# Two DiT-like blocks on one core: another order of all steps, and unused products of the identity on TensorE in the first and last unit

## The chip, the cores and the metric

The kernel runs on one core of one Trainium2 chip. The metric is the device time of one execution in microseconds (us); several runs of a kernel are summed up by their median.

## The reference

The input is x of 4 x 512 x 128 in float32 (batch B = 4, N = 512 positions, D = 128), a condition vector of 128 per batch entry and a context of 32 x 96 per batch entry. Two blocks follow one another; both have 16 heads of 64. Cut to its core:

```
# layer 0, with adaLN norms, rotary embedding and biases
a = _adaln(x, cond, ln1_w, ...)
x = _attn(a, a, sa_wq, sa_wkv, sa_wo, sa_bo) + x             # self-attention with RoPE
a = _adaln(x, cond, ln1_w, ...)
x = _attn(a, _ln(context), ca_wq, ca_wkv, ca_wo, ca_bo) + x  # cross-attention with RoPE
f = _adaln(x, cond, ln2_w, ...)
x = gelu(f @ ff_w1 + ff_b1) @ ff_w2 + ff_b2 + x

# layer 1, no RoPE
x = _attn(_ada_ln(x, t, n1), same, q1, k1, v1, o1) + x
x = _attn(_ada_ln(x, t, n2), context, q2, k2, v2, o2) + x
a, gate = split(_ada_ln(x, t, n3) @ ff_w1 + ff_b1)
x = (a * gelu(gate)) @ ff_w2 + ff_b2 + x
```

## The kernel before

The work is cut into 8 units, one per layer and batch entry (unit 0 to 3 are layer 0, 4 to 7 layer 1), and each unit into 8 pairs of heads, so that there are 64 pairs g = 0 to 63. A float32 operand that needs accuracy is kept as two fp32r parts, a high one and a low one, and `three()` (L902 to L904) makes one projection of 128x512 as three products of high and low parts, all but the one of both low parts.

A pair goes through these kinds of steps. `q` and `k` project on TensorE; in layer 0 `rot_q` and `rot_k` apply the rotary embedding, with a multiply and a shuffle on VectorE (L1494, L1495) and a multiply and an add on GpSimd (L835, L837), except for the rotation of k(0), of which VectorE does all four (L1498, L1500); `hi` rounds to the high part on ScalarE (L1254), `lo` makes the low part on GpSimd in layer 0 and on VectorE in layer 1 (L1506). `sm` is the scores (L1023, four steps of a pair: sm(g,0) to sm(g,3)), `max` their row maxima on VectorE (L1518), `exp` the exponentials on ScalarE (L1270), `t` and `tc` the turns of the probabilities through TensorE (L1034) and the copy of these out of PSUM on ScalarE (L1280), `b`, `bs`, `bl` the part of the turn that goes through VectorE and DMA, `av` the weighing of the values (L1060), `r` and `rc` the reciprocals' turn, `o` the scaling of the result (L1537). Behind the eighth pair of a unit stands `out` (L1074).

A unit further has three norms, each of `norm` (statistics, L1439 and L1443), `root`, `normalise` (L1461), `turn` (four transposes of the normalised rows, L979), `shift` (L1471), `high` (L1235) and `low` (L1513: the product's second operand `h_lo`). The first feeds q, k and the values, the second the cross-attention (`cq`, `cs` its scores, `cmax`, `csub`, `cexp`, `csum`, `cnorm`, `turn_p`, `cout` at L1108), the third the feed-forward part (`gate`, `gelu` at L1317, `up`, `hid`, `fout` at L1124). Weights are split once (`whi`, `wlo`: L1394, L1397), and the context of a layer is normalised, turned (L924) and projected once (`ctxn`, `ctxt`, `kt`, `vt`, `krot`, `vw`, `kw`). gelu and exp need different tables on ScalarE, so each group of gelus stands between two table loads.

What sets the order is a list. `Plan` takes three tables of times, PAIR_TIMES (a pair's steps, by layer, repeated every PERIOD = 17), UNIT_TIMES (a unit's steps, by layer, repeated every 136) and ONCE_TIMES (steps that happen once), sorts all steps by them, and every engine does the steps that belong to it in this one order. The times in the tables are nothing but sorting keys. Between engines there are semaphores `S[...]`, whose counts come from the same list. PSUM tiles are rings: three banks `pj_bank` for projections and turns, two `s_pair` for scores, one `o_bank` for weighing, and in SBUF two `rot_b` for rotations; a step claims the next slot of its ring and waits until the step that had it before is through.

Of the kernel before, what the change touches and what calls it, by code (L numbers as in the profile page):

```python
# [15 lines left out]
UNITS = LAYERS * B  # L16
H, DH = 16, 64
J, CD = 32, 96
P = 128
# [57 lines left out]
def root_newton(dve, half_var, sq, y, step, n):  # L77
# [15 lines left out]
        "q": (-29.709,),  # L93
        "rot_q": (-25.631,),
        "hi_q": (-20.353,),
        "lo_q": (-17.601,),
        "k": (-23.296,),
        "rot_k": (-19.247,),
        "hi_k": (-16.33,),
        "lo_k": (-16.293,),  # L100
        "sm": (-10.055, 0.26),
        "max": (-5.394, -4.425, -0.914, -0.584),
        "exp": (-8.192, -7.147, -6.599, -5.67, -0.449, 0.247, 0.511, 0.59),
        "recip": (6.076,),
        "r": (7.073,),
        "rc": (6.955,),
        "t": (1.796, 2.235, 2.281, 3.875, 4.72, 4.99),
        "tc": (2.726, 2.963, 3.016, 3.501, 3.689, 4.988),
        "av": (17.679,),
        "o": (25.265,),  # L110
        "rd": (10.636,),
        "b": (2.446, 3.519, 4.854, 7.942),
        "bs": (1.317, 1.906),
        "bl": (3.94, 7.887),
    },
    False: {
        "q": (-17.356,),
        "hi_q": (-22.853,),
        "lo_q": (-16.836,),
        "k": (-16.943,),  # L120
        "hi_k": (-21.653,),
        "lo_k": (-16.86,),
        "sm": (-15.462, 0.282),
        "max": (-9.514, -8.313, -0.186, 0.037),
        "exp": (-11.817, -7.689, -6.907, -6.628, -1.666, -1.236, -0.848, -0.74),
        "recip": (5.414,),
        "r": (5.638,),
        "rc": (6.127,),
        "t": (2.255, 2.717, 2.814, 3.96, 4.33, 4.736),
        "tc": (1.48, 2.399, 3.001, 3.344, 3.953, 4.53),  # L130
        "av": (17.321,),
        "o": (28.435,),
        "rd": (15.325,),
        "b": (0.762, 2.265, 3.03, 5.022),
        "bs": (-0.039, 2.862),
        "bl": (4.484, 8.963),
# [4 lines left out]
        "norm0": (-42.255,),  # L141
        "root0": (-38.054, -37.092, -37.018, -36.648),
        "normalise0": (-33.069,),
        "turn0": (-32.832,),
        "shift0": (-30.264,),
        "high0": (-31.146,),
        "low0": (-29.947,),
        "v": (-1.707, 8.408, 8.972, 11.899, 14.273, 54.071, 65.362, 75.578),
        "bias0": (82.108,),
        "out": (140.916, 140.954, 140.973, 140.981),  # L150
        "res0": (145.577,),
        "norm1": (145.812,),
        "root1": (148.778, 149.646, 154.321, 155.496),
        "normalise1": (157.519,),
        "bias1": (158.453,),
        "turn1": (156.735,),
        "shift1": (160.845,),
        "high1": (156.661,),
        "low1": (162.093,),
        "load": (141.668,),  # L160
        "cq": (160, 161.351, 171.4, 171.858, 183.777, 185.624, 193.763, 200.52),
        "rot_cq": (165.429, 165.673, 175.65, 175.717, 186.056, 186.607, 197.592, 203.196),
        "cs": (171.304, 179.724, 192.208, 206.316),
        "turn_c": (175.022, 184.184, 196.948, 210.026),
        "cmax": (178.039, 194.841, 198.674, 211.351),
        "csub": (177.73, 194.798, 199.311, 207.534),
        "cexp": (182.431, 195.355, 204.045, 210.528),
        "csum": (194.535, 205.376, 206.294, 213.057),
        "cnorm": (192.636, 203.326, 208.695, 210.015),
        "turn_p": (195.969, 209.086, 214.003, 215.712),  # L170
        "cout": (215.501, 220.165, 220.9, 220.901),
        "res1": (220.011,),
        "norm2": (220.329,),
        "root2": (221.746, 222.391, 223.053, 223.165),
        "normalise2": (223.492,),
        "bias2": (236.412,),
        "turn2": (225.043,),
        "shift2": (227.486,),
        "high2": (225.455,),
        "low2": (229.636,),  # L180
        "gate": (228.714, 229.317, 229.344, 230.089),
        "gelu": (228.18, 228.34, 228.341, 228.67),
        "fout": (250.179, 251.591, 253.471, 254.266),
        "res2": (256.79,),
    },
    False: {
        "norm0": (-40.419,),
        "root0": (-38.851, -35.849, -34.191, -29.52),
        "normalise0": (-28.692,),
        "turn0": (-30.307,),  # L190
        "shift0": (-27.561,),
        "high0": (-29.799,),
        "low0": (-25.932,),
        "v": (-8.542, -7.925, -4.268, 3.153, 22.149, 39.078, 75.356, 75.663),
        "bias0": (45.999,),
        "out": (140.937, 146.793, 149.65, 151.088),
        "res0": (149.896,),
        "norm1": (151.968,),
        "root1": (152.025, 154.382, 154.744, 157.402),
        "normalise1": (158.406,),  # L200
        "bias1": (194.747,),
        "turn1": (156.591,),
        "shift1": (160.221,),
        "high1": (156.558,),
        "low1": (160.584,),
        "cs": (159.602, 169.805, 181.688, 182.522),
        "turn_c": (163.261, 166.782, 183.6, 185.138),
        "cmax": (164.24, 169.805, 184.473, 189.241),
        "csub": (143.987, 148.417, 208.576, 216.796),
        "cexp": (164.524, 169.582, 183.249, 186.695),  # L210
        "csum": (170.626, 178.952, 189.627, 193.142),
        "cnorm": (165.082, 182.491, 238.061, 240.692),
        "turn_p": (182.097, 183.905, 197.225, 197.244),
        "cout": (192.018, 193.075, 199.573, 201.14),
        "res1": (199.566,),
        "norm2": (200.415,),
        "root2": (204.966, 207.828, 209.263, 209.501),
        "normalise2": (210.594,),
        "bias2": (249.116,),
        "turn2": (209.549,),  # L220
        "shift2": (212.033,),
        "high2": (209.555,),
        "low2": (212.588,),
        "gate": (212.849, 213.115, 218.151, 222.509),
        "gelu": (212.881, 213.269, 215.284, 222.109),
        "up": (216.686, 217.942, 221.704, 223.7),
        "hid": (217.611, 219.03, 227.097, 227.233),
        "fout": (226.197, 226.263, 227.252, 231.244),
        "res2": (234.343,),
    },  # L230
}
ONCE_TIMES = {
    ("ada", 0): (-321.136,),
    ("vecs", 0): (-33.149,),
    ("whi",): (
        -295.744, -227.112, -205.835, -46.754, -29.428, -28.449, -10.909, 15.406, 39.117, 436.817, 459.722,
        483.638, 511.408, 518.021, 523.524, 589.363, 654.507),
    ("wlo",): (
        -31.839, -31.075, -30.467, -28.553, -19.95, 2.406, 5.76, 30.073, 49.818, 460.775, 479.339, 510.731,
        524.587, 538.623, 538.937, 598.515, 660.233),  # L240
# [1485 lines left out]
```

## Time and profile before

| | |
|---|---|
| median of 3 runs | 1151.75 us (1148.79 to 1152.27) |
| the profiled execution, its own time | 1150.12 us |
| its span in the profile | 1148.3 us |
| busy: TensorE (PE) | 1056.4 us, 92% |
| busy: VectorE (DVE) | 872.3 us, 76% |
| busy: ScalarE (ACT) | 775.9 us, 68% |
| busy: GpSimd (POOL) | 427.7 us, 37% |
| mean granted clock of TensorE | 0.98 of full |

The span is what the trace covers; 1.8 us of the execution's time lie around it. PE's weight loads (PEld) overlap its products and are not counted in its share. A clock of 1.00 stands for 2.4 GHz and 0.5 for 1.2 GHz. In a row of the timeline the number ahead of the engine is how long the group took from its first start to its last end, `x4` is the count of its instructions, and the brackets tell how long the engine was idle before it and what ended that.

### The profile page before, as it was taken

How to read it: one execution, taken by the hardware profiler on the slowest of the kernel's cores; microseconds unless marked ns; L12 is line 12 of the kernel's file. 1: busy time of each engine (PE TensorE's matmuls, PEld its weight loads, DVE VectorE, ACT ScalarE, POOL GpSimd, SP SyncE). 2: the span in 40 equal slices, each digit the busy share in tenths (PEclk: the TensorE clock that was granted, in tenths of full speed). 3: DMA queues.
4: the chain of work that ended last, by engine and by line, in shares of the span. 5: the costliest groups of instructions: out<-in, count | busy, mean ns of one | idle time of the engine just before them, and what ended most of it. 6: DMA issues, size and time to landing. Idle time of an engine off the chain costs nothing.

```text
span 1148.3 us, 20404 instructions
## 1 busy us (share of the span) xinstructions
PE 1056.4 (92%) x6398; PEld 684.3 (60%) x6398; DVE 872.3 (76%) x1881; ACT 775.9 (68%) x1827; POOL 427.7 (37%) x352
## 2 busy tenths in 40 slices
PE   3999999998999999998999989999999999999855
PEld 2666675565755666545665646765666666666454
DVE  7776859997599976999768976687749776786454
ACT  2787756667667676677766767678767787679501
POOL 2755437974389644896106400030002100120021
PEclk9999999999999999999999999999999999999976
DMA  7255443332322322223433394332323333233400
GB/s 202 69 143 162 148 129 111 93 84 69 96 67 74 94 80 77 77 77 97 104 93 109 103 137 135 86 104 63 103 76 102 93 80 97 65 94 76 118 1 9
DMA packets 140746, 108.99 MB, mean 95 GB/s; under 512 B 31456, under 2 KB 110176, under 8 KB 140640
## 3 DMA queue, kind: packets, MB, share of 16 engines
q1 hardware_dynamic: 139920, 106.39, 34.9%
q10 hardware_dynamic: 720, 1.31, 0.4%
q8 instruction: 52, 0.85, 0.3%
q14 instruction: 54, 0.44, 0.1%
HBM read 67.53 MB, written 40.11 MB: 94 GB/s over the span
## 4 chain that ended last, share of the span: by engine, by line
PE 61%; DVE 15%; POOL 12%; ACT 6%; issue 4%; DMA 1%; DVEq 0%; SPq 0%; ACTq 0%
PE o_bank L1060 14%; PE s_pair L1023 13%; PE pj_bank L1034 9%; PE pj_bank L902 5%; POOL rot_b L835 5%; PE pj_bank L1074 4%; PE pj_bank L903 4%; PE pj_bank L904 4%; DVE negmax L1518 4%; POOL cqT L837 3%; PE pj_bank L1108 3%; PE pj_bank L1124 3%; POOL rot_a L837 2%; ACT probs_a L1270 2%; ACT probsT L1280 2%
## 5 line engine op out<-in xcount | busy, mean ns | idle before, releaser
L1518 DVE TENSOR_REDUCE negmax<-s_pair 128x2 f32<-128x1024 f32 x256 | 303.1, 1213 | 82.3 <-PE s_pair L1023 81.7
L1280 ACT COPY probsT<-pj_bank 128x512 f32<-128x512 f32 x384 | 202.6, 600 | 132.4 <-PE pj_bank L1034 132.0
L1060 PE MATMUL o_bank<-probsT,v_sb 128*64 128x512 f32 x1024 | 238.3, 605 | 0.2 <-DMA probsT<-turned_s 0.2
L1270 ACT ACTIVATE probs_b<-s_pair,negmax 128x512 f32<-128x512 f32 x256 | 172.9, 688 | 66.8 <-DVE negmax L1518 66.4
L835 POOL TENSOR_TENSOR rot_b<-rot_b,rope_cs 128x512 f32<-128x512 f32 x95 | 124.8, 1314 | 162.8 <-DVE rot_b L1495 162.8
L1270 ACT ACTIVATE probs_a<-s_pair,negmax 128x512 f32<-128x512 f32 x256 | 174.2, 687 | 13.7 <-DVE negmax L1518 12.3
L859 POOL TENSOR_TENSOR c_probs<-c_probs,c_negmax 128x512 f32<-128x512 f32 x32 | 33.6, 1049 | 344.6 <-DVE c_negmax L1565 344.6
L1034 PE MATMUL pj_bank<-ident,probs_a 128*128 128x128 f32 x768 | 155.2, 284 | 4.6 <-DVE rot_b L1495 1.8
L1060 PEld LDWEIGHTS o_bank<-probsT,v_sb 128*64 128x64 f32 x1024 | 68.8, 138 | 137.2 <-issue 135.6
L1034 PE MATMUL pj_bank<-ident,probs_b 128*128 128x128 f32 x768 | 146.6, 273 | 0.0
L1023 PE MATMUL s_pair<-k_hi,q_hi 64*128 64x512 f32 x512 | 120.9, 461 | 22.7 <-ACT probs_a L1270 21.9
L1034 PEld LDWEIGHTS pj_bank<-ident,probs_a 128*128 128x128 f32 x768 | 87.9, 140 | 59.2 <-ACT probs_b L1270 22.3
L1023 PE MATMUL s_pair<-k_lo,q_hi 64*128 64x512 f32 x512 | 104.8, 397 | 0.0
L1023 PE MATMUL s_pair<-k_hi,q_lo 64*128 64x512 f32 x512 | 104.4, 396 | 0.0
L1023 PEld LDWEIGHTS s_pair<-k_hi,q_hi 64*128 64x128 f32 x512 | 49.5, 185 | 90.4 <-ACT probs_a L1270 44.5
L1034 PEld LDWEIGHTS pj_bank<-ident,probs_b 128*128 128x128 f32 x768 | 95.9, 141 | 0.0
L837 POOL TENSOR_TENSOR rot_a<-rot_a,rot_b 128x512 f32<-128x512 f32 x63 | 80.5, 1278 | 4.9
L1495 DVE STREAM_SHUFFLE rot_b<-pj_bank 128x512 f32<-128x512 f32 x96 | 70.6, 736 | 0.0
L826 POOL TENSOR_TENSOR x_new<-x_new,bias_rows 128x512 f32<-128x512 f32 x16 | 20.5, 1279 | 118.2 <-DVE h_f L1461 118.2
L1494 DVE TENSOR_TENSOR rot_a<-pj_bank,rope_cs 128x512 f32<-128x512 f32 x64 | 43.9, 685 | 26.9 <-PE pj_bank L904 25.3
L1552 DVE STREAM_TRANSPOSE turned_b<-probs_b 128x256 f32<-128x256 f32 x128 | 52.1, 417 | 10.3 <-ACT probs_b L1270 10.1
L1023 PEld LDWEIGHTS s_pair<-k_lo,q_hi 64*128 64x128 f32 x512 | 50.5, 188 | 11.2
(182 smaller groups left out, 1954.1 us busy)
## 6 DMA issues: line engine op xcount, KB each, us to landing
turned_s<-turned_b SPq DMA_DIRECT2D x512, 64.0 KB, 1.8
probsT<-turned_s SPq DMA_DIRECT2D x128, 256.0 KB, 2.7
r_sb<-r_s SPq DMA_DIRECT2D x128, 128.0 KB, 3.0
stage<-w SPq DMA_DIRECT2D x11, 256.0 KB, 3.1
vw_s<-x_new SPq DMA_DIRECT2D x8, 256.0 KB, 2.8
vw<-vw_s SPq DMA_DIRECT2D x32, 64.0 KB, 2.3
x_sb<-x SPq DMA_DIRECT2D x4, 256.0 KB, 3.2
probs_a<-w ACTq DMA_DIRECT2D x4, 256.0 KB, 5.4
```

What stands on the lines that cost most here:

```text
L835: pool.tensor_tensor(swapped, swapped, rope_cs[:, 1, :], ALU.mult).then_inc(S["sin_mul"], 1)
L837: pool.tensor_tensor(out, out, swapped, ALU.add).then_inc(S["rope_add"], 1)
L902: pe.matmul(out, a_hi, b_hi, start=True, stop=False)
L903: pe.matmul(out, a_lo, b_hi, start=False, stop=False)
L1023: ins = pe.matmul(out[:, head, :], q[half(head), c, ts], k[half(head), c, :], start=(n == 0), stop=(n == 2))
L1034: ins = pe.transpose(pj("t", g, i)[:, t * P:(t + 1) * P], prob_rows(g, t)[:, head, kt * P:(kt + 1) * P], ident[:, :])
L1060: ins = pe.matmul(o_bank[half(head), :], v_sb[:, kt, h * DH:(h + 1) * DH], probsT[:, kt, head, :], start=(kt == 0), stop=(kt == KT - 1))
L1270: act.activation(prob_rows(g, t)[:, head, :], scores("sm", g, t)[:, head, :], ACT.Exp, bias=negmax[:, g % 2, t, head:head + 1], accum_out= ...
L1280: act.copy(by_block(probsT[:, i // 2, i % 2, :]), pj("t", g, i).rearrange("p (t b n) -> p t b n", t=QT, n=BLK)).then_inc(S["pt_made"], 1)
L1495: dve.stream_shuffle(b2, bank_, SWAP).then_inc(S["rope_mul"], 1)
L1518: dve.tensor_reduce(negmax[:, g % 2, t, :], scores("sm", g, t)[:, :, :], AX_X, ALU.max, negate=True).then_inc(S["max_made"], 1)
L1552: dve.transpose(out.rearrange("p c (t n) -> p t c n", n=BLK), rows[:, :, (KT - 1) * P:].rearrange("p t (c n) -> p t c n", n=BLK)).then_inc ...
```

## The change

All numbers of the three tables are replaced, so that the steps of each kind stand elsewhere among the others; the steps are the same. PERIOD, the rings, the engines and the helpers stay. One entry of the tables, as an example (of layer 0):

```diff
 PAIR_TIMES = {
     True: {
-        "q": (-29.709,),
-        "rot_q": (-25.631,),
+        "q": (-31.143,),
+        "rot_q": (-27.873,),
...
```

Beside that TensorE gets products of the 128x128 identity with itself into `o_bank`, whose result nothing reads. At the end of the program (the last unit, u = 7) they wait for `o` of the last pair, which is the last reader of `o_bank`; at the start (pair 0) nothing has been put there yet.

```diff
+            def keep_busy(n):
+
+                for _ in range(n):
+                    pe.matmul(o_bank[:, 0:P], ident[:, :], ident[:, :], start=True, stop=True)
+
+            def keep_busy_at_end(u, n):
+
+                if u == UNITS - 1:
+                    pe.wait_ge(S["o_made"], at("o_made", "o", UNITS * PAIRS - 1))
+                    keep_busy(n)
+
             def turn_context(li, i):
+                if not li:
+                    keep_busy(45)
...
             def turn_norm(u, n):
 
+                if n:
+                    keep_busy_at_end(u, 20)
                 claim("turn", u, n)
...
                 norm = {"q": 0, "k": 0, "cq": 1, "f": 2}[name]
+                if step == ("q", 0):
+                    keep_busy(15)
+                if step == first_hidden:
+                    keep_busy_at_end(u, 12)
                 pe.wait_ge(*norm_lows(u, norm))
...
             def cross_scores(u, i):
...
+                if i == 0:
+                    keep_busy_at_end(u, 12)
                 claim("cs", u, i)
...
             def cross_out(u, i):
 
                 li, b = layer(u)
+                keep_busy_at_end(u, 12)
                 pe.wait_ge(S["c_made"], at("c_made", "turn_p", u, i))
```

Three places of the order follow. The first is TensorE's queue at the start of the program, before (L914: products of the condition; L979: turn of the first norm; L902 to L904: q(0), k(0) and q(1); L924: turn of the context):

```order
L914 MATMUL pj_bank<-condT,turned_b 128x4 x4
L979 MATMUL pj_bank<-ident,h_f 128x128 x4
L902 MATMUL pj_bank<-h_hi,q_w_hi 128x512
L903 MATMUL pj_bank<-h_hi,q_w_lo 128x512
L904 MATMUL pj_bank<-h_lo,q_w_hi 128x512
L902 MATMUL pj_bank<-h_hi,k_w_hi 128x512
L903 MATMUL pj_bank<-h_hi,k_w_lo 128x512
L904 MATMUL pj_bank<-h_lo,k_w_hi 128x512
L902 MATMUL pj_bank<-h_hi,q_w_hi 128x512
```

and the same place after (L922 are the added products):

```order
L915 MATMUL pj_bank<-condT,turned_b 128x4 x4
L995 MATMUL pj_bank<-ident,h_f 128x128 x4
L922 MATMUL o_bank<-ident 128x128 x15
L903 MATMUL pj_bank<-h_hi,q_w_hi 128x512
L904 MATMUL pj_bank<-h_hi,q_w_lo 128x512
L905 MATMUL pj_bank<-h_lo,q_w_hi 128x512
L903 MATMUL pj_bank<-h_hi,k_w_hi 128x512
L904 MATMUL pj_bank<-h_hi,k_w_lo 128x512
L905 MATMUL pj_bank<-h_lo,k_w_hi 128x512
L922 MATMUL o_bank<-ident 128x128 x45
L938 MATMUL pj_bank<-ident,h_f 96x128
L903 MATMUL pj_bank<-h_hi,q_w_hi 128x512
```

15 products stand ahead of q(0) and 45 behind k(0), and q(1) moves behind the turn of the context. On VectorE at the same place the low part of the first weight (`q_w_lo`) now stands ahead of the first norm's statistics, and that of the second (`k_w_lo`) ahead of its root.

The second place is TensorE in a unit of layer 0, between the feed-forward hidden products of unit 0 and the weighing of pair 13; `h_f` in the row of L979 is the normalised input of the next unit. Before:

```order
L902 MATMUL pj_bank<-h_hi,k_w_hi 128x512
L903 MATMUL pj_bank<-h_hi,k_w_lo 128x512
L904 MATMUL pj_bank<-h_lo,k_w_hi 128x512
L1023 MATMUL s_pair<-k_hi,q_hi 128x512 x2
L1023 MATMUL s_pair<-k_hi,q_lo 128x512 x2
L1023 MATMUL s_pair<-k_lo,q_hi 128x512 x2
L1023 MATMUL s_pair<-k_hi,q_hi 128x512 x2
L1023 MATMUL s_pair<-k_hi,q_lo 128x512 x2
L1023 MATMUL s_pair<-k_lo,q_hi 128x512 x2
L1060 MATMUL o_bank<-probsT,v_sb 64x512 x8
L979 MATMUL pj_bank<-ident,h_f 128x128 x4
```

and after:

```order
L903 MATMUL pj_bank<-h_hi,k_w_hi 128x512
L904 MATMUL pj_bank<-h_hi,k_w_lo 128x512
L905 MATMUL pj_bank<-h_lo,k_w_hi 128x512
L995 MATMUL pj_bank<-ident,h_f 128x128 x4
L1043 MATMUL s_pair<-k_hi,q_hi 128x512 x2
L1043 MATMUL s_pair<-k_hi,q_lo 128x512 x2
L1043 MATMUL s_pair<-k_lo,q_hi 128x512 x2
L1043 MATMUL s_pair<-k_hi,q_hi 128x512 x2
L1043 MATMUL s_pair<-k_hi,q_lo 128x512 x2
L1043 MATMUL s_pair<-k_lo,q_hi 128x512 x2
L1080 MATMUL o_bank<-probsT,v_sb 64x512 x8
```

The turn of the next unit's first norm moves from behind the weighing to ahead of the scores sm(14,2).

The third place is TensorE at the end of the program, from the last cross scores to the first hidden product of the last unit. Before:

```order
L904 MATMUL pj_bank<-h_lo,kw_hi 128x512
L1108 MATMUL pj_bank<-vw,c_probsT 128x128 x8
L1108 MATMUL pj_bank<-vw,cqT 128x128 x8
L979 MATMUL pj_bank<-ident,h_f 128x128 x4
L902 MATMUL pj_bank<-h_hi,cq_w_hi 128x512
```

and after:

```order
L905 MATMUL pj_bank<-h_lo,kw_hi 128x512
L922 MATMUL o_bank<-ident 128x128 x12
L1131 MATMUL pj_bank<-vw,c_probsT 128x128 x4
L922 MATMUL o_bank<-ident 128x128 x12
L1131 MATMUL pj_bank<-vw,c_probsT 128x128 x4
L922 MATMUL o_bank<-ident 128x128 x12
L1131 MATMUL pj_bank<-vw,cqT 128x128 x4
L922 MATMUL o_bank<-ident 128x128 x12
L1131 MATMUL pj_bank<-vw,cqT 128x128 x4
L922 MATMUL o_bank<-ident 128x128 x20
L995 MATMUL pj_bank<-ident,h_f 128x128 x4
L922 MATMUL o_bank<-ident 128x128 x12
```

A group of products stands ahead of each of the four cross outputs, of the turn of the third norm and of the first hidden product; the same goes for the turn of the second norm (20) and the first cross scores (12), just ahead of this place.

## Rows read from the trace of the kernel before

**Rows 1.** Page, busy time, share of the span and instructions by engine.

```profile
PE 1056.4 (92%) x6398; PEld 684.3 (60%) x6398; DVE 872.3 (76%) x1881; ACT 775.9 (68%) x1827; POOL 427.7 (37%) x352
```

**Rows 2.** Windows: stretch, length, busy (count) of PE PEld DVE ACT POOL, clock, DMA share, GB/s.

```profile
161.30:302.30 141.00, 131.06 (x787) 82.29 (x786) 116.78 (x254) 94.26 (x223) 93.53 (x75) 0.99 0.34 91
...
847.10:974.00 126.90, 123.98 (x770) 80.62 (x770) 94.84 (x201) 96.31 (x226) 12.15 (x11) 1.00 0.33 88
...
1090.10:1148.30 58.20, 32.72 (x172) 28.25 (x172) 29.17 (x83) 7.79 (x11) 10.87 (x10) 0.73 0.02 5
```

**Rows 3.** Timeline of PE at the start: start, duration, instruction, idle time before it.

```profile
15.39 0.79 PE L902 MATMUL pj_bank<-h_hi,q_w_hi 128*128 128x512 f32 x1 [3.43 <-DVE h_lo L1513]
...
18.97 0.63 PE L904 MATMUL pj_bank<-h_lo,q_w_hi 128*128 128x512 f32 x1
...
27.21 0.80 PE L1023 MATMUL s_pair<-k_hi,q_hi 64*128 64x512 f32 x2 [0.24 <-DVE k_lo L1506]
...
31.74 0.39 PE L903 MATMUL pj_bank<-v_w_hi,h_lo 128*128 128x512 f32 x1
```

**Rows 4.** Timeline of DVE at the start.

```profile
18.91 0.68 DVE L1494 TENSOR_TENSOR rot_a<-pj_bank,rope_cs 128x512 f32<-128x512 f32 x1
...
20.28 1.74 DVE L1498 TENSOR_TENSOR rot_b<-rot_b,rope_cs 128x512 f32<-128x512 f32 x1
...
26.38 0.68 DVE L1506 TENSOR_TENSOR k_lo<-rot_a,k_hi 128x512 fp32r<-128x512 f32 x1
...
34.19 2.35 DVE L1518 TENSOR_REDUCE negmax<-s_pair 128x2 f32<-128x1024 f32 x2 [1.15 <-PE s_pair L1023]
```

**Rows 5.** Timeline of PE: cross outputs of unit 0 and of the last unit.

```profile
238.89 1.95 PE L1108 MATMUL pj_bank<-vw,c_probsT 128*128 128x128 f32 x16
...
1114.99 3.78 PE L1108 MATMUL pj_bank<-vw,c_probsT 128*128 128x128 f32 x16 [3.49 <-DVE c_probsT L1580]
```

**Rows 6.** Timeline of PE in a unit of layer 0, where it waits.

```profile
224.71 0.50 PE L1023 MATMUL s_pair<-k_hi,q_hi 64*128 64x512 f32 x2 [0.83 <-ACT probs_a L1270]
...
262.30 0.49 PE L1023 MATMUL s_pair<-k_hi,q_hi 64*128 64x512 f32 x2 [2.85 <-ACT probs_a L1270]
...
265.21 4.52 PE L1060 MATMUL o_bank<-probsT,v_sb 128*64 128x512 f32 x16
...
272.68 0.50 PE L902 MATMUL pj_bank<-h_hi,q_w_hi 128*128 128x512 f32 x1 [0.36 <-DVE h_lo L1513]
```

**Rows 7.** POOL's dense stretch: windows row, and the timeline of its ends.

```profile
185.75:235.15 49.40, 45.30 (x251) 25.27 (x248) 45.19 (x85) 31.96 (x79) 48.30 (x40) 1.00 0.33 86
...
185.75 1.62 POOL L835 TENSOR_TENSOR rot_b<-rot_b,rope_cs 128x512 f32<-128x512 f32 x1 [2.16 <-DVE rot_b L1495]
...
235.47 0.50 PE L1023 MATMUL s_pair<-k_hi,q_hi 64*128 64x512 f32 x2
...
325.29 0.67 DVE L1494 TENSOR_TENSOR rot_a<-pj_bank,rope_cs 128x512 f32<-128x512 f32 x1
```

**Rows 8.** Timeline of ACT, the exp table's load behind the gelus.

```profile
259.50 1.28 ACT L1270 ACT_TABLE_LOAD   x1
```

**Rows 9.** Timeline of PE in a unit of layer 1, its largest wait.

```profile
947.74 0.50 PE L902 MATMUL pj_bank<-h_hi,q_w_hi 128*128 128x512 f32 x1 [1.23 <-DVE h_lo L1513]
```

**Rows 10.** Timeline of PE at the end of the program.

```profile
1103.61 1.15 PE L979 MATMUL pj_bank<-ident,h_f 128*128 128x128 f32 x4 [4.47 <-DVE h_f L1461]
1107.14 0.76 PE L902 MATMUL pj_bank<-h_hi,kw_hi 128*128 128x512 f32 x1 [2.37 <-DVE h_lo L1513]
...
1121.68 3.78 PE L1108 MATMUL pj_bank<-vw,cqT 128*128 128x128 f32 x16 [2.91 <-DVE cqT L1580]
1130.33 1.15 PE L979 MATMUL pj_bank<-ident,h_f 128*128 128x128 f32 x4 [4.86 <-DVE h_f L1461]
1133.76 0.79 PE L902 MATMUL pj_bank<-h_hi,cq_w_hi 128*128 128x512 f32 x1 [2.28 <-DVE h_lo L1513]
...
1141.10 1.95 PE L1124 MATMUL pj_bank<-f,cqT 128*128 128x128 f32 x16
```

More of the change, by code:

```diff
@@ L92 @@
     True: {
-        "q": (-29.709,),
-        "rot_q": (-25.631,),
[L95 to L114, printed above, removed]
+        "q": (-31.143,),
+        "rot_q": (-27.873,),
+        "hi_q": (-18.718,),
+        "lo_q": (-20.014,),
+        "k": (-21,),
+        "rot_k": (-21.72,),
+        "hi_k": (-15.7,),
+        "lo_k": (-16.469,),
+        "sm": (-13.544, -0.003),
+        "max": (-9.644, -8.475, -1.267, -0.309),
@@ L119 @@
[L119 to L136, printed above, removed]
+        "q": (-17.357,),
+        "hi_q": (-19.901,),
+        "lo_q": (-16.664,),
+        "k": (-18.203,),
+        "hi_k": (-20.871,),
+        "lo_k": (-17.282,),
+        "sm": (-15.143, -0.027),
+        "max": (-10.837, -9.458, -0.448, 0.078),
+        "exp": (-11.985, -7.871, -5.729, -4.659, -2.112, -0.364, -0.109, -0.002),
+        "recip": (5.192,),
+        "r": (6.693,),
@@ L177 @@
[L177 to L184, printed above, removed]
+        "norm0": (-44.642,),
+        "root0": (-41.439, -40.853, -39.84, -39.538),
+        "normalise0": (-39.538,),
+        "turn0": (-34.548,),
+        "shift0": (-35.983,),
+        "high0": (-36.702,),
@@ new lines @@
+        "low0": (-33.517,),
+        "v": (-0.699, 7.584, 13.79, 13.875, 33.54, 48.367, 64.366, 76.376),
+        "bias0": (77.903,),
+        "out": (141.552, 141.743, 141.945, 142.888),
+        "res0": (145.332,),
+        "norm1": (147.385,),
+        "root1": (148.321, 154.603, 155.028, 156.28),
+        "normalise1": (157.202,),
+        "bias1": (156.766,),
+        "turn1": (155.547,),
+        "shift1": (158.713,),
+        "high1": (156.103,),
+        "low1": (159.812,),
+        "load": (142.869,),
@@ L185 @@
+        "gelu": (226.262, 226.324, 226.429, 226.671),
+        "fout": (242.345, 248.329, 249.257, 253.374),
+        "res2": (251.518,),
     },
     False: {
[L187 to L195, printed above, removed]
@@ L220 @@
[L220 to L229, printed above, removed]
+        "norm0": (-44.062,),
+        "root0": (-43.451, -42.611, -41.437, -40.089),
@@ L230 @@
+        "hid": (217.298, 217.319, 228.822, 230.553),
+        "fout": (230.017, 233.604, 235.911, 236.081),
+        "res2": (235.505,),
     },
@@ L274 @@
+    ("kwld",): (627.301,),
 }
@@ L885, in _ @@
             pe.wait_ge(id_made, 2)
+            first_hidden = next(s for s in plan.steps if s[0] in ("gate", "up") and s[1] == UNITS - 1)
             def claim(*step):
```

219 lines of the change are left out of this document (118 added, 101 removed).

## The prediction

> **What bounds the kernel now.** I began with the page's busy shares: TensorE is busy for 1056 of the 1148.3 us [rows 1], so 92 us are all that better filling of TensorE can give back. The second view is the table by stretch [rows 2]. A unit of layer 1 (847 to 974) leaves TensorE 2.9 us idle, a unit of layer 0 (161 to 302) 9.9, and the end behind the last attention pair (1090 to 1148) 25.5 at a mean granted clock of 0.73. The third is the engine's own order of time at the start [rows 3]: TensorE does the projections of pair 0 with a pitch of 0.43 us (the 0.63 at 18.97 is of that kind), waits until 27.21 for k_lo, and is down to 0.23 only from 31.74 on; the clock column says 1.00 there, the durations say the low level, 1.2 GHz. From about 40 us TensorE is dense. So three places count: the start, the waits of the layer-0 units, and the end.
>
> **Price of an identity product.** One is an fp32 128x128x128 product, two records on TensorE, as in L1108. Sixteen such records lasted 1.95 us at the high clock and 3.78 at the low one [rows 5]; less about 0.17 of pipeline at the end that is 0.112 and 0.224 a record. So 15 products cost 3.4 or 6.7 us, 45 cost 10.1 or 20.2, 20 cost 4.5 or 9.0, 12 cost 2.7 or 5.4. They are waited for only by what stands behind them on TensorE, but there always.
>
> **The start.** VectorE now does the first weight's low part ahead of the norm. Weight low parts last 0.68, and rotations of pair 0 wait in the same queue [rows 4]. That low part and a second one in front of the roots make the first norm later by what doesn't fit VectorE's waits, so that the turn of the norm ends at 12.6 instead of 12.0. There the 15 products begin. The first q needs h_lo, which I put at 16.3 (15.39 before [rows 3]). How soon does the clock rise? In this trace 2.7 us after 1107.14, 3.6 after 1133.76 and 4.0 after 27.21, while 4.2 us of work from 15.39 did not raise it. I take 4.0: by 16.6 some 18 records are done, the other 12 take 1.4, and q starts at 18.0. That is 1.7 us of products in front of ready work. q and k then take 1.4 instead of 2.9, so k ends at 19.4 (18.3 before). On VectorE the rotation of q, a low part and the rotation of k follow: k's begins at 20.8 instead of 18.91, k_lo ends 1.9 later than its 27.06 [rows 4]. The 45 products run 10.1 us from 19.4 to 29.5 and end 0.5 behind k_lo; the turned context and the second q, 1.0, are behind them, so the first scores start at 30.5 (27.21). They are quicker, 1.5 instead of 2.9, but the rotation of q(1) now follows q(1) and holds max(0,0). Through two maxima (2.35) and a rotation (1.35) max(0,3) ends about 1.6 later than its 36.54 [rows 4], and the scores of pair 1 start 1.6 later too, since POOL now does 3.1 us of the context keys ahead of lo_k(1). The values of the context (1.05 on TensorE) are done by then instead of behind it, so **+0.6**. With the clock up after 2.7 us it is 0, with all 15 products at the low clock +2.0.
>
> A look beside that sum: the multiply at 20.28 on VectorE lasted 1.74 where its kind takes 0.68, with POOL at work [rows 4]. The Trainium skill, "SBUF — State Buffer" (SBUF: two separate sides), says that a VectorE instruction with two SBUF inputs and a GpSimd one that reads SBUF shut each other out for a whole instruction. By that rule the low part that now stands right behind the rotation of q could wait out POOL's multiply, 1.6 in [rows 7], and the start would be about +1.5 instead of +0.6.
>
> **The layer-0 units.** Three times (units 0 to 2) the same new order applies. The waits show at 224.71 (0.83), 262.30 (2.85) and 272.68 (0.36) [rows 6].
>
> The first lies in a stretch that POOL bounds, which is why I don't count it. From 185.75 POOL has 48.3 of 49.4 us filled with 40 instructions, up to lo_k(13) at 235.1, and the scores of pair 13 start at 235.47 [rows 7]. The new order has the same POOL instructions between rot_q(11) and lo_k(13), so TensorE can fill its holes there and still meet pair 13 no earlier. What can move is the stretch's start and its 0.3 us of slack. The start: out (64 records, 7.2) moves behind the scores sm(17,0) and sm(17,1), which gives VectorE the maxima of pair 17 during out, and one values product (0.7) leaves the place in front of sm(17,2). My walk has q(19) end at 323.0 instead of 324.5, but the rotation on VectorE, behind the same norm, shift and divide, at 324.5 instead of 325.29 [rows 7]: 0.8. With the slack 1.1 a unit.
>
> The hole at 262.30 stays: ScalarE loads the table for gelu, does four, and loads the exp table back at 259.50 before exp(14,0) [rows 8]; nothing of that is moved, and sm(14,2) waits for exp(14,1). But the turn of the next unit's norm, four transposes, now stands in front of sm(14,2) instead of behind the next weighing. The root ends near 261.1 and normalise near 262.3, so the turn ends at 262.6 and costs sm(14,2) 0.3, hidden by exp(14,3) at 263.4. It takes 0.5 us of work out of the dense part and removes the 0.36 at 272.68, where q waited for h_lo. That is 0.9. Together 2.0 a unit, **-6.0** for three, between 0 (POOL's stretch gets a gap: in my walk csub(0,2) has 2.3 us to spare) and -8.
>
> **Layer 1.** Every pair now has k ahead of q, and lo_k between the two last maxima, so the last exps come some 0.5 later; weighing (3.6 us) stands between, so it costs nothing. The wait of 1.23 at 947.74, q of the next unit for h_lo [rows 9], goes: turn of the next norm is now some 10 us earlier, behind fout. Twice, -2.4; the same turn at the change of layers gives -0.5. Against that, gate(u,2) now holds its bank until a gelu behind exp(g,7), with 1.28 of table load [rows 8]; t(g,1) would wait 0.4 to 0.8, three times: +1.8. Net **-1.1**, between -4 and +2.
>
> **The end.** The order is the same but for gates and ups that alternate; the products decide. Behind out TensorE idled 4.47 us (to 1103.61) and 2.37 (to 1107.14) [rows 10]. 20 products last 4.5, so the turn starts as before, at the high clock; it ends at 1104.5, and 12 products reach to 1107.2. The first cross scores then take 0.75 instead of 1.65, so VectorE, POOL and ScalarE's chain is 0.8 earlier, and the first cross output is ready at 1114.2 instead of 1114.99 [rows 5]. Before it TensorE rests from 1112.7. The groups of 12 between the four outputs cost: the third starts at 1121.4 (1121.68 before [rows 10], though ready at 1120.9), and 0.9 + 2.7 + 0.9 later, at 1125.9, the fourth ends; before, 1125.46. So +0.45 here. The next 20 fit the 4.86 of 1130.33, the next 12 end 0.6 later than 1133.76. The 24 products of gate and up last 5.6 instead of the 7.34 up to 1141.10 [rows 10]. Sum: +0.6 - 1.7 = **-1.1**, -2 at best; if the clock falls in the rest before the first output, the groups there add 2.0: +0.9.
>
> **Rivals.** A: the order gives nothing in the end: the layer-0 places are POOL's and ScalarE's (for it: [rows 7, 8]; against: the moved turn is work out of a dense stretch). Then +0.6 - 0 - 1.1 - 1.1, 1.6 us less than now. B, slower: the products do not raise or hold the clock. At the start 15 take 6.7, q and k 2.6, 45 take 20.2, and the first scores come at 43.7: +14.7 behind the catch-up above. At the end each 20 overruns its wait by 4.5, each 12 by 3.0, and three groups between outputs cost 5.4 each: +31. With the order that is +39, 1190 us; it decides as soon as a quarter of it is paid. Against it: fp32 records of the same shape run at 0.112 in every dense unit. C: the turn in the hole at 262 keeps the clock up. Behind the hole the weighing from 265.21 took 4.52 [rows 6], where I count 3.65 for its kind elsewhere, and the six score products ahead of it lost another 0.6: 1.5 a unit, -4.5 more, 1139.6. Against it: the rest from 259.4 to the turn stays, and four transposes fill 0.5 us of it; I give C little.
>
> **The numbers.** The sum is +0.6 - 6.0 - 1.1 - 1.1 = -7.6 on the profiled execution's 1150.1 us, 1142.5. That execution lay 1.6 below the median of the three runs, 1151.75, so I predict 1144. Chances: forecast 0.60, A 0.22 (1150.1 as a median), B 0.13, C 0.05. About 0.3%, 3.5 us, is what can be told from no change. The forecast's slow end (start +2, end +0.9, half the order) reaches 1151, so 0.03 of it counts as no change: faster 0.62, same 0.25, slower 0.13. The range leaves out B and the very ends: 1138 (layer 0 at -8, layer 1 at -4, end -2) to 1153.
>
> **What would show it.** Right: the first scores near 30.5 us and dense work from about 41; the turn between k and sm(14,2) in the hole; the wait of 1.23 gone; clock 1.00 from 1104 to the end, with the cross outputs done about 0.4 later and the gates 1.7 shorter. Wrong: identity records at 0.224 at the end, a gap on POOL between 186 and 235, a start that is not later, or new waits of TensorE in the layer-1 units beyond 1 us.

## The result, and the profile after

The changed kernel takes 1145.67 us (median of 5 runs, 1145.21 to 1145.94) against 1149.29 us before (median of 5 runs beside it): a ratio of 0.9961 with a 95% interval of 0.9945 to 0.9976. A second group on another chip gave 0.9950 (0.9937 to 0.9963). So it is faster by about 0.4%, where the prediction had 1144 us, 0.7% below its 1151.75 (the median of the first three of these runs of the kernel before). The profiled execution took 1145.67 us, 4.45 less than that of before; its span is 1143.9 us.

First the page's busy shares of the changed kernel, which answer to [rows 1]:

```profile
PE 1087.7 (95%) x6742; PEld 717.8 (63%) x6742; DVE 873.7 (76%) x1881; ACT 768.3 (67%) x1821; POOL 428.3 (37%) x352
```

The 344 instructions more on PE are the 172 identity products, two records each. So PE's busy time says nothing here: 31 us more of it, and 4.4 us less of time. The windows, which answer to [rows 2] (a unit of layer 0, a unit of layer 1, the end):

```profile
305.20:445.20 140.00, 131.76 (x788) 82.96 (x786) 116.78 (x254) 93.85 (x224) 93.62 (x75) 0.99 0.29 79
...
845.40:970.70 125.30, 123.15 (x770) 80.42 (x769) 95.53 (x201) 94.20 (x224) 12.12 (x11) 1.00 0.34 90
...
1086.00:1143.90 57.90, 51.08 (x398) 47.32 (x396) 29.23 (x83) 7.80 (x11) 10.87 (x10) 1.00 0.03 8
```

PE's idle time falls from 9.9 to 8.2 us in a unit of layer 0 and from 2.9 to 2.1 in one of layer 1, and the end has the full clock. Then the start, by the timeline of PE ([rows 3] before):

```profile
12.30 4.44 PE L922 MATMUL o_bank<-ident 128*128 128x128 f32 x30
16.50 0.48 PE L903 MATMUL pj_bank<-h_hi,q_w_hi 128*128 128x512 f32 x1
...
17.97 10.21 PE L922 MATMUL o_bank<-ident 128*128 128x128 f32 x90
...
28.92 0.50 PE L1043 MATMUL s_pair<-k_hi,q_hi 64*128 64x512 f32 x2
...
42.79 0.50 PE L1043 MATMUL s_pair<-k_hi,q_hi 64*128 64x512 f32 x2 [0.27 <-POOL k_lo L853]
```

The 30 records of the first 15 products last 4.44 us, which at 0.224 and 0.112 a record is, as an estimate, some 8 at the low clock and 22 at the high one; q follows at the high clock. The scores of pair 1 start at 42.79, 0.7 later than before.

The next fence is the timeline of GpSimd's dense stretch and its end, in order of time ([rows 7] before):

```profile
186.50 1.63 POOL L835 TENSOR_TENSOR rot_b<-rot_b,rope_cs 128x512 f32<-128x512 f32 x1 [2.02 <-DVE rot_b L1518]
...
234.17 0.62 ACT L1277 CAST k_hi<-rot_a 128x512 fp32r<-128x512 f32 x1 [1.30 <-POOL rot_a L837]
234.69 2.04 ACT L1303 COPY probsT<-pj_bank 128x512 f32<-128x512 f32 x4
...
235.27 1.28 POOL L853 TENSOR_TENSOR k_lo<-rot_a,k_hi 128x512 fp32r<-128x512 f32 x1
...
235.33 0.44 PE L1054 MATMUL pj_bank<-ident,probs_a 128*128 128x128 f32 x2 [1.55 <-ACT probsT L1303]
...
235.91 0.60 PE L903 MATMUL pj_bank<-h_hi,q_w_hi 128*128 128x512 f32 x1
...
239.00 0.73 PE L1043 MATMUL s_pair<-k_hi,q_hi 64*128 64x512 f32 x2
```

Here is a wait that the kernel before does not have. ScalarE stands at hi_k(13), which waits for GpSimd's rotation; the copies of pair 12's turned probabilities are queued behind it, and TensorE waits 1.55 us for one of them. GpSimd's k_lo(13) ends at 236.55, but the scores of pair 13 start at 239.00, 2.45 later (0.35 before), since the products from 235.91 to 239 ran at the low clock (pitch 0.43).

The hole and layer 1, by the timeline of PE ([rows 6, 9] before):

```profile
265.19 1.01 PE L995 MATMUL pj_bank<-ident,h_f 128*128 128x128 f32 x4 [2.19 <-DVE h_f L1484]
...
268.75 4.37 PE L1080 MATMUL o_bank<-probsT,v_sb 128*64 128x512 f32 x16
...
910.87 0.50 PE L903 MATMUL pj_bank<-h_hi,cq_w_hi 128*128 128x512 f32 x1 [0.49 <-DVE h_lo L1536]
...
913.86 0.48 PE L903 MATMUL pj_bank<-h_hi,cq_w_hi 128*128 128x512 f32 x1 [0.62 <-ACT c_probsT L1340]
```

The turn stands in the hole, but the weighing behind it still takes 4.37 us. In layer 1 the wait of 1.23 is gone, and two of 0.49 and 0.62 at the hidden products have come. Last the end, by the timeline of PE ([rows 5, 10] before):

```profile
1095.54 4.63 PE L922 MATMUL o_bank<-ident 128*128 128x128 f32 x40
1100.17 1.01 PE L995 MATMUL pj_bank<-ident,h_f 128*128 128x128 f32 x4
...
1110.78 1.16 PE L1131 MATMUL pj_bank<-vw,c_probsT 128*128 128x128 f32 x8 [1.47 <-DVE c_probsT L1603]
...
1118.03 1.06 PE L1131 MATMUL pj_bank<-vw,cqT 128*128 128x128 f32 x8
1118.92 2.84 PE L922 MATMUL o_bank<-ident 128*128 128x128 f32 x24
1121.60 1.06 PE L1131 MATMUL pj_bank<-vw,cqT 128*128 128x128 f32 x8
1122.49 4.63 PE L922 MATMUL o_bank<-ident 128*128 128x128 f32 x40
1127.53 1.00 PE L995 MATMUL pj_bank<-ident,h_f 128*128 128x128 f32 x4 [0.40 <-DVE h_f L1484]
...
1130.97 0.48 PE L903 MATMUL pj_bank<-h_hi,cq_w_hi 128*128 128x512 f32 x1
...
1136.65 1.95 PE L1147 MATMUL pj_bank<-f,cqT 128*128 128x128 f32 x16
```

The identity products run at 0.112 a record there, and gate and up take 5.68 us (1130.97 to 1136.65) instead of 7.34.

Where did the 4.45 us come from? I cut the trace at the scaling `o` of the last pair of each unit (pairs 7, 15, 23, 31, 39, 63) and at the end of VectorE's last instruction:

| from, to | before, us | changed | difference |
|---|---|---|---|
| start to o(7) | 158.50 | 159.44 | +0.94 |
| o(7) to o(31): three layer-0 periods | 423.91 | 424.21 | +0.30 |
| o(31) to o(39): change of layers | 135.97 | 135.68 | -0.29 |
| o(39) to o(63): three layer-1 periods | 372.61 | 368.21 | -4.40 |
| o(63) to the end | 54.57 | 53.57 | -1.00 |

The same cuts in four more traces with this order (the changed kernel again, the order alone, one group, no start products; all below) give -0.9 to -2.5 for the three layer-0 periods and -3.7 to -4.4 for those of layer 1. So the +0.30 is the bad end of what varies from execution to execution. The first and the last row vary as much: in the second trace of the changed kernel they are +2.10 and +0.64.

### The profile page after: what moved, and what is told of

The parts are those of the page before. It is cut to its first block, busy times and chain, and to the rows that moved or that the text cites. A ratio compares the mean times of both kernels' runs of the same rounds, so it can differ in the third digit from the quotient of the medians.

```text
span 1143.9 us, 21086 instructions
## 1 busy us (share of the span) xinstructions
PE 1087.7 (95%) x6742; PEld 717.8 (63%) x6742; DVE 873.7 (76%) x1881; ACT 768.3 (67%) x1821; POOL 428.3 (37%) x352
## 4 chain that ended last, share of the span: by engine, by line
PE 66%; DVE 13%; POOL 11%; ACT 4%; issue 4%; DMA 1%; SPq 1%; DVEq 0%; ACTq 0%
PE o_bank L1080 15%; PE s_pair L1043 13%; PE pj_bank L1054 11%; PE pj_bank L1094 4%; PE pj_bank L903 4%; POOL rot_b L835 4%; PE pj_bank L904 3%; PE pj_bank L905 3%; DVE negmax L1541 3%; PE o_bank L922 3%; PE pj_bank L1131 3%; PE pj_bank L1147 3%; POOL cqT L837 2%; POOL rot_a L837 2%; ACT probsT L1303 2%
## 5 line engine op out<-in xcount | busy, mean ns | idle before, releaser
L1303 ACT COPY probsT<-pj_bank 128x512 f32<-128x512 f32 x384 | 199.7, 604 | 88.3 <-PE pj_bank L1054 87.7
L1575 DVE STREAM_TRANSPOSE turned_b<-probs_a 128x256 f32<-128x256 f32 x128 | 53.3, 428 | 54.2 <-ACT probs_a L1293 54.1
```

The lines of the kernel that those rows point to most:

```text
L1303: act.copy(by_block(probsT[:, i // 2, i % 2, :]), pj("t", g, i).rearrange("p (t b n) -> p t b n", t=QT, n=BLK)).then_inc(S["pt_made"], 1)
L1575: dve.transpose(out.rearrange("p c (t n) -> p t c n", n=BLK), rows[:, :, (KT - 1) * P:].rearrange("p t (c n) -> p t c n", n=BLK)).then_inc ...
```

## The experiments

My theory after the result: the order carries the gain, in layer 1; in layer 0 it loses at the new wait what it gains elsewhere (the run on ScalarE's queue below speaks against this part); the products give 1 us at the end. The rival: the products carry the gain. Ratios are against the kernel before on the same chip, with 95% intervals; edits are against the changed kernel unless said otherwise.

**The order alone.** All calls of `keep_busy` and `keep_busy_at_end` are taken out.

> The new order with every identity product taken out. My theory (the order carries the gain, nearly all of it in layer 1; the products give 1 us at the end and change the start by less than 0.5): 1 to 1.5 us slower than the changed kernel, 2 to 2.6 us faster than before; the clock falls again behind out, and gate and up take 7.3 us. Rival (the products carry the gain, the order nothing): within 0.5 us of before.

Measured: 1147.37 us, ratio 0.9971 (0.9959 to 0.9982). The order alone has most of the gain, so the rival falls. From o(63) to the end it takes 54.78 us, 1.2 more than with the products, and its cross outputs are at the low clock as before:

```profile
1110.50 3.78 PE L1120 MATMUL pj_bank<-vw,c_probsT 128*128 128x128 f32 x16 [3.27 <-DVE c_probsT L1592]
```

**The products alone.** The tables of before, with all products.

> The identity products with the tables of before. My theory: the end gains 1 us, the start 0 to 0.5, nothing else moves: 1 to 1.5 us faster than before. Rival (the products carry the gain): 3.5 us faster than before.

Measured: 1151.22 us, ratio 1.0008 (0.9995 to 1.0021): no gain in the runs. Its trace has the two terms, 0.4 us at the start and 1.0 behind o(63), but the change of layers was 0.8 longer, and the last weighing waited longer for the tile that is turned by DMA:

```profile
1088.98 1.07 PE L1080 MATMUL o_bank<-probsT,v_sb 128*64 128x512 f32 x2 [0.87 <-DMA probsT<-turned_s]
```

(0.15 at the same place before). So 1.4 us show in the stages' rows and not in the median. My expectation, 1 to 1.5 us in the time, was missed.

**ScalarE's queue.** Only the place of hi_k(13), (21) and (29) changes:

```diff
+                if name == "hi_k" and g < B * PAIRS and g % PAIRS == 5:
+                    times = (-15.1,)
```

> The changed kernel, with hi_k of pair 5 of each layer-0 unit moved on ScalarE behind two copies of turned probabilities (of pair 4). My theory (TensorE's new wait of 1.55 us near 235, 377 and 517 us is ScalarE's queue: hi_k waits for GpSimd's rotation and holds the copies): the wait goes, the scores of pair 13 start at about 236.8 instead of 239.0, behind lo_k at 236.55, those of pairs 21 and 29 about 0.8 to 1 us earlier each; 3 to 4 us faster than the changed kernel, 1142. Rival (GpSimd bounds the stretch either way, or the copies are late for another reason): pair 13 still near 239, time within 0.5 us of the changed kernel.

Measured: 1143.37 us, ratio 0.9935 (0.9922 to 0.9949). The wait goes, as the timeline of PE shows, and the scores follow k_lo by 0.1 us at all three places:

```profile
376.53 0.44 PE L1056 MATMUL pj_bank<-ident,probs_a 128*128 128x128 f32 x2 [0.42 <-ACT probsT L1305]
...
377.87 0.50 PE L1045 MATMUL s_pair<-k_hi,q_hi 64*128 64x512 f32 x2 [0.20 <-POOL k_lo L855]
```

But the layer-0 periods hardly change: 139.83 and 142.12 us for o(15) to o(31) against 139.76 and 142.22 in the changed kernel's second trace. The scores of pair 21 come 1.0 us earlier behind the start of the stretch, and the next stretch starts 1.0 us later behind them (90.1 against 89.1). At the turn in the hole 0.3 us of the 1.0 are left (26.7 us behind k_lo(21) against 27.1), 57 us behind it nothing. So the 3 to 4 us that I expected do not stand in the rows: what ScalarE's queue costs is 1.1 us of TensorE's time, which is given back within half a unit, plus the clock, where it falls. The medians, taken beside the kernel before, put this kernel 1.7 to 3.0 us ahead of the changed one (0.9935 against 0.9950 and 0.9961), with intervals that overlap.

**One group at the cross outputs.**

```diff
-                keep_busy_at_end(u, 12)
+                keep_busy_at_end(u, 12 if i == 0 else 0)
```

> The changed kernel without the three groups of 12 between the cross outputs of the last unit; the one ahead of the first stays. My theory (the three groups are waited for, and without them the clock is low for a few us): the fourth output ends 1 to 2.5 us earlier than its 1122.5, the 20 products behind it run partly at the low clock and give up to 1 us of it back: 0.5 to 1.5 us faster than the changed kernel. Rival (the groups keep the clock up for all that follows): outputs, turn and gates at the low clock, 1 to 2 us slower than the changed kernel.

Measured: 1142.95 us, ratio 0.9928 (0.9915 to 0.9940). Behind o(63) it takes 52.32 us instead of 53.57, -1.25 as expected; the timeline of PE:

```profile
1109.52 1.13 PE L1131 MATMUL pj_bank<-vw,c_probsT 128*128 128x128 f32 x8 [0.35 <-DVE c_probsT L1603]
1114.80 3.75 PE L1131 MATMUL pj_bank<-vw,cqT 128*128 128x128 f32 x16 [4.15 <-DVE cqT L1603]
1118.34 5.74 PE L922 MATMUL o_bank<-ident 128*128 128x128 f32 x40
1123.92 0.60 PE L995 MATMUL pj_bank<-ident,h_f 128*128 128x128 f32 x4
```

Without groups the clock falls in the wait of 4.15, the third and fourth output and the first of the 20 products are slow, and still the outputs end earlier. So the three groups cost more than they give. The rest of the distance between the two profiled executions is the layer-0 part: 421.45 us for the three periods instead of 424.21.

**The changed kernel again, and no start products.** The second has no 15 and no 45.

> The changed kernel once more, beside the others of this group. If its trace's low clock at 236 to 239 us (unit 0) belongs to the order, it is there again; my theory is that it belongs to that execution alone, since the order without products and the kernel with one group have the same wait there at the full clock: the scores of pair 13 then start near 237.4, and units 0, 1 and 2 each take 0.6 to 1.1 us less than before. Time: 3.6 to 4.5 us faster than before.

> The changed kernel without the 15 and the 45 products at the start. My theory: the first scores come earlier than 28.9 but run at the low clock, and by pair 6 the kernel is 0.3 to 0.7 us behind the changed one (0.66 in the run of the order alone): within 1 us of the changed kernel. Rival (the products at the start are waited for and cost more than the clock gives): 1 us faster than the changed kernel.

Measured: 0.9950 (0.9937 to 0.9963) and 0.9963 (0.9949 to 0.9977); the difference of the two is too small for these runs. In the second trace of the changed kernel the scores of pair 13 follow k_lo by 1.09 us, not 2.45: the wait of 1.55 belongs to the order, the low clock behind it to that execution. Its three layer-0 periods are 0.5, 0.7 and 0.6 us shorter than before, at the low end of the 0.6 to 1.1 that I expected. But it is the slowest of its group, since the clock fell at another place, behind the wait ahead of `out` of the last unit, which takes 9.04 us there and 7.41 in the first trace; the timeline of PE, first trace and second:

```profile
1088.29 7.41 PE L1094 MATMUL s_pair<-wo,oT 128*128 128x128 f32 x64 [1.43 <-DVE oT L1560]
...
1087.99 9.04 PE L1094 MATMUL s_pair<-wo,oT 128*128 128x128 f32 x64 [1.79 <-DVE oT L1560]
```

Without start products the first scores start at 28.99 at the low clock and o(7) comes at 161.29, against 159.44 and 160.60 with them; but the order alone, also without them, has 160.10. So what the start products are worth is not shown.

**Products in the hole.** Nine more, ahead of a first norm's turn; they wait for `o` of pair 4 of the unit that is running there.

```diff
                 if n:
                     keep_busy_at_end(u, 20)
+                elif 1 <= u < 4:
+                    pe.wait_ge(S["o_made"], at("o_made", "o", PAIRS * u - 4))
+                    keep_busy(9)
```

> The changed kernel with 9 more identity products in the hole of units 0 to 2, ahead of the moved turn (they wait for o of pair 12, which is done by then). Theory (what is left in the hole is the clock that falls in its 2.2 us of idle time and stays low for about 4 us of work): turn, scores and weighing behind the hole at the full clock, 1.3 to 1.7 us less a unit, 4 to 5 us faster than the changed kernel. Rival (the hole's price is ScalarE's table load, or the stretch behind it is bound by GpSimd): the clock stays up but pair 15 or the next dense stretch starts when it did, less than 1.5 us in all.

The edit put them ahead of the turns at 127, 265 and 405 us: the hole in pairs 8 to 15 belongs to the turn of unit 2, and the turn at 127 is in a dense place. Measured: 1148.45 us, ratio 0.9982 (0.9972 to 0.9993), slower than the changed kernel beside it. In its trace the two holes give 1.2 and 1.1 us (from the scores of pairs 13 and 21 to the next stretch, beside the second trace of the changed kernel), and the second scores of pair 6 are 1.5 later behind the turn at 127. So neither theory came true. That trace is of its fastest execution; why the others were up to 5 us slower stays open.

**The same with other groups at the end.** `keep_busy_at_end(u, (18, 0, 19, 0)[i])` at the cross outputs.

> The kernel with the 9 products in the hole and with groups of 18, 0, 19 and 0 instead of four times 12 ahead of the cross outputs of the last unit. Expected at the end: the fourth output 2.5 to 2.9 us earlier behind out than in the changed kernel (26.95 us there), at the full clock, and nothing given back: with 4 to 5 us of the hole 6.5 to 8 us faster than the changed kernel. Rival (the clock falls between the outputs without their groups): 1.3 us at the end, as with one group.

Measured: 1144.83 us, ratio 0.9948 (0.9935 to 0.9961); 3.6 us faster than the kernel without the new groups, but only 0.3 faster than the changed kernel, where I expected 6.5 to 8: the holes' gain does not show in the time, and in its trace the clock fell behind the wait of 1.55 at two of three places. From o(63) to the end 50.91 us instead of 53.57: -2.66, as expected, at the full clock. The timeline of PE:

```profile
1114.53 1.13 PE L1134 MATMUL pj_bank<-vw,c_probsT 128*128 128x128 f32 x8 [0.35 <-DVE c_probsT L1606]
1115.49 4.41 PE L922 MATMUL o_bank<-ident 128*128 128x128 f32 x38
1119.73 1.13 PE L1134 MATMUL pj_bank<-vw,cqT 128*128 128x128 f32 x8
1121.11 1.13 PE L1134 MATMUL pj_bank<-vw,cqT 128*128 128x128 f32 x8 [0.24 <-DVE cqT L1606]
```

The 19 products fill the wait between the pairs of outputs, and nothing stands in front of an output that is ready.

**Products in the right holes, and with the other edits.** `2 <= u <= 4` in place of `1 <= u < 4`: the turns at 265, 405 and 545. Then this with hi_k moved and the groups 18, 0, 19, 0; and these two without the holes.

> The changed kernel with 9 more products ahead of the turns at 265, 405 and 545 us (in the run before this they stood ahead of the turns at 127, 265 and 405: the first of these is a dense place and cost 1.5 us there, while the two others each gave 1.1 to 1.2). Theory (what the hole still costs is the clock behind it): 3.3 to 3.6 us faster than the changed kernel. Rival (the rest of the loss of the run before, 3 us in the median against 0.9 the other way in its trace, comes from the products themselves): not faster than the changed kernel.

> Three edits together: hi_k of pair 5 behind two copies, 9 products in the three holes, groups of 18, 0, 19, 0 at the cross outputs. Theory (each removes a cost of its own: the wait of 1.55 with the clock that sometimes falls behind it, 3.4 us of the holes, 2.7 of the end): 7 to 9 us faster than the changed kernel, 1137. Rival (the stretches of GpSimd take the gain of the first two): 3 to 4 us faster than the changed kernel.

> hi_k and the groups of 18, 0, 19, 0, without products in the holes. Theory: 2.7 us of the end and 0.5 to 1.5 of hi_k, 3 to 4 us faster than the changed kernel; the difference to the kernel with all three is what the holes' products are worth. Rival: as fast as the kernel with all three (the products in the holes are worth nothing).

Measured: 0.9936 (0.9924 to 0.9948), 0.9893 (0.9878 to 0.9907) and 0.9924 (0.9912 to 0.9937), that is 1144.25, 1138.97 and 1142.42 us beside 1151.26 before. The kernel with all three beats the one without the holes by 3.45 us. Beside the changed kernel (0.9950 and 0.9961 in their groups) the holes alone are 1.6 to 2.9 us faster, where I expected 3.3 to 3.6, and their intervals overlap; all three are 6.6 to 7.8 faster, where I expected 7 to 9. The timeline of PE of the kernel with all three, at the end of the stretch and in the hole:

```profile
236.06 0.50 PE L1048 MATMUL s_pair<-k_hi,q_hi 64*128 64x512 f32 x2 [0.20 <-POOL k_lo L855]
...
260.32 2.17 PE L924 MATMUL o_bank<-ident 128*128 128x128 f32 x18
262.69 1.01 PE L1000 MATMUL pj_bank<-ident,h_f 128*128 128x128 f32 x4 [0.21 <-DVE h_f L1489]
...
265.56 3.65 PE L1085 MATMUL o_bank<-probsT,v_sb 128*64 128x512 f32 x16
```

The weighing takes 3.65 us, not 4.37 or 4.52. The period o(15) to o(23) is 138.36 us, against 139.83 with hi_k alone and 140.48 before; beside the kernel without the holes the three layer-0 periods are 1.9, 1.4 and 1.3 us shorter. With the holes alone it is 140.06 in the one trace, in which the clock fell behind the wait of 1.55 at two of three places (the scores follow k_lo by 2.57 and 2.61 us), and 138.61 in the kernel of the run with the wrong holes, where it didn't fall there. So the holes are worth 1.1 to 1.9 us a unit by themselves, and moving hi_k is worth little but for the falls: none of the nine places in the three traces with that edit shows one. Nine places without a fall are few, as most places with the wait of 1.55 show none either.

**GpSimd's order of before.** rot_k(13) goes ahead of the last of the unit's rotations of cross queries, and a maximum and a subtraction ahead of it, in place of the edit on ScalarE.

```diff
-        "cmax": (175.339, 183.895, 198.579, 208.748),
-        "csub": (181.889, 195.111, 197.67, 209.28),
+        "cmax": (175.339, 183.895, 196.96, 208.748),
+        "csub": (181.889, 195.111, 196.97, 209.28),
...
+                if name == "rot_k" and g < B * PAIRS and g % PAIRS == 5:
+                    times = (-24.0,)
```

> In place of the edit on ScalarE, GpSimd's order of before at the place: rot_k of pair 5 ahead of the last rot_cq and the third csum's step, with its maximum and subtraction ahead of it; products in the holes and groups 18, 0, 19, 0 as above. Theory (the copies waited because GpSimd came to rot_k 2.5 us later than before): the wait of 1.55 goes without any edit on ScalarE, the scores of pair 13 follow lo_k by 0.1 to 0.4, within 1.5 us of the kernel with the edit on ScalarE. Rival (the copies are late for another reason): the wait stays, 1 us slower or more.

Measured: 1144.70 us, ratio 0.9942 (0.9930 to 0.9955), 5.7 us slower than with the edit on ScalarE. The wait of 1.55 is gone, and one of 2.75 stands in its place:

```profile
233.38 1.26 POOL L839 TENSOR_TENSOR cqT<-cqT,rot_b 128x512 f32<-128x512 f32 x1
...
234.74 1.32 PE L1115 MATMUL pj_bank<-cqT,k_diag 128*64 128x512 f32 x4 [2.75 <-issue]
...
240.84 0.50 PE L1048 MATMUL s_pair<-k_hi,q_hi 64*128 64x512 f32 x2
```

These are the cross scores cs(0,3), which start 0.10 us behind the rotation of cross queries that rot_k(13) now stands ahead of. In the new order they stand ahead of the turns of pair 12; before, behind three of these. So in the new order of TensorE the rotation cannot simply go back to its old place: what the turns gain, the cross scores lose. The rival's time came true, by a wait that neither theory had named.

## Why the prediction was right, and where not

**The time.** 1145.67 lies in 1138 to 1153, and faster by a little over 0.3% was the likeliest case. But it is 3.6 us less than the kernel before beside it (5.4 in the second group), where the sum had 7.6; that the time itself is only 1.7 above the 1144 owes 2.5 us to the kernel before, whose median was 1151.75 in three runs and 1149.29 in five. And of the sum, +0.6 - 6.0 - 1.1 - 1.1, two terms were wrong by 6.3 and by 3.6 us in the profiled execution, and more than half of the one was made up by the other. So much of the hit was luck.

**The start, +0.6.** Right in kind, and too small: later first scores, in part made up, +0.94 at o(7) in the first trace and +2.10 in the second. The 15 products began at 12.30 (12.6 forecast); h_lo was ready at 16.2 (16.3). The clock rose earlier than the 4.0 us I took: q at 16.50 (18.0 forecast), first scores at 28.92 (30.5). The second trace has 17.60 and 30.03, so both lie in what happens. The scores of pair 8 start 0.05 us later than before in one trace, 1.2 in the other. The low part right behind the rotation of q started at 18.71 and lasted 0.68 us, so it did not wait out GpSimd's multiply, which started at 18.98 and lasted 1.55; the wait that would have made +1.5 of the +0.6 did not come. The Trainium skill, "SBUF — State Buffer" (SBUF: two separate sides), gives the shared ports to whichever instruction starts first. The trace does not speak against that: the low part was first here.

**The layer-0 units, -6.0: the step that failed.** The moved turn costs sm(14,2) 0.3 us, as forecast (it starts 3.82 later than before, sm(14,0) 3.48). What failed first is "the new order has the same POOL instructions ..., so TensorE can fill its holes there and still meet pair 13 no earlier": GpSimd's stretch did keep its length (49.4 to 50.3 us before, 49.5 to 50.1 now), but TensorE met pairs 13, 21 and 29 later, by 1.1 us behind k_lo instead of 0.2 to 0.4, and by 2.5 where the clock fell. I had counted the instructions between rot_q(11) and lo_k(13) and not looked at their order: rot_k(13) comes behind two cross rotations, a subtraction and a normalisation, ScalarE has hi_k(13) ahead of the copies, and TensorE the turns behind these. From the start of the stretch to these scores it is 50.6 to 51.2 us without the fall, 49.7 to 50.5 before: +0.7 to +1.5 at one place, where I had -0.3.

Between the scores of pair 13 and the start of the next dense stretch of GpSimd I forecast 1.7 us less, and the rows seem to bear it out: 91.24 before (235.47 to 326.71) and 89.58 now (239.00 to 328.58), which is 1.66; the four other traces with this order give 1.2 to 2.2. But this way is short because the scores at its head are late. With hi_k moved the scores follow k_lo by 0.1 us, and the way behind them is only 1.2 and 0.6 us shorter than before; the unit is no shorter than with the wait. So the 1.7 failed too, and the wait of 1.55 does not explain the missing gain. What bounded the unit in its place is shown in part: nine products in the hole, which keep the clock up there, take 1.1 to 1.9 us off a unit. The rest is open. Where the clock does not fall at pair 13, a unit gives 0.1 to 1.1 us and not 2.0, three units 2.5 at best, and +0.30 in the profiled execution, where it fell once.

**Layer 1, -1.1: mis-sized.** The change of layers gave 0.3 (0.5 forecast), the three periods 4.4. The wait of 1.23 went, as forecast, in the two units that had it. The gate's bank costs its 0.62 a unit at 913.86, inside the 0.4 to 0.8, at a hidden product and not at the turns. With smaller waits these make most of the 0.8 us of idle time that [rows 2] and the window of after show. The same two rows show PE's busy time down from 123.98 to 123.15 us with 770 records each. I had no term for that, and it is half of the gain. From start to start of TensorE's records, in o(47) to o(55), it stands where one kind of product follows another: 325 such places, waits over 0.19 us left out, take 72.6 us before and 71.8 now, and the 442 steps within a kind 51.7 both times. Of these 0.9 us 0.5 are 16 steps from the third product of a score to the first of the next, 0.260 before and 0.230 now. Why these are shorter, no run shows.

**The end, -1.1: right, where the clock did not fall ahead of it.** -1.00 in the profiled execution. In the second trace it is +0.64, of which the slow `out` is 1.6; it stands ahead of all the products of the end. The first output came 0.76 earlier behind o(63) (0.8 forecast), the fourth 0.65 later (0.45), gate and up took 1.66 less (1.7).

**The rivals.** A, with nothing from the order, names what layer 0 does in the profiled execution, but layer 1 refutes it. B is out: 0.112 a record at the end. C: the turn in the hole did not keep the clock up (4.37 for the weighing); nine products there did (3.65), worth 1.1 to 1.9 us a unit, against the 1.5 that C had. So C was right on the price of the low clock in the hole and wrong on what keeps it up.

## What to carry to other kernels

When an order changes, compare in each engine's queue what now stands ahead of the instruction that another engine waits for, not how many instructions a stretch holds: here a late rotation on GpSimd held a rounding on ScalarE, the copies behind it and then TensorE. Unused products pay where they fill a wait whose end is known and stand behind nothing that is ready; as many as the wait is long, and none between two pieces of work that are ready. A wait that is taken away need not shorten the period: here 1.1 us of it went, and later waits took the time. To show what bounds a unit, look at the period and not only at the wait.

## What the runs showed that I had not expected

The clock falls behind a wait of 1.55 us in some executions and not in others: in the eight traces that have this wait three times each, 6 of 24 show the scores 2.45 to 2.61 us behind k_lo, the other 18 show 1.08 to 1.10. Five of the six are in the three kernels with products in a hole; why, these runs don't tell. And executions of one kernel on one chip spread over 3 to 5 us (the changed kernel 1143.5 to 1147.0 in its second group), of which the traces show four places: this fall; a fall behind the wait ahead of `out` of the last unit (1.6 us, in the second trace of the changed kernel and in that of the kernel with all three edits); q's start between 16.5 and 18.5 us with the products at the start; and a weighing's wait for the tile that comes by DMA (0.15 to 0.87 us at the last pair, 1.05 in two waits at the change of layers in the kernel with all three edits). A term of 1 us is therefore better read from the stage's rows than from the median, and from those of several executions.
